# A hybrid attention kernel: side steps of the last three chunks placed by a table, and a power on GpSimd in the layer norms

### What is the reference?

```python
def reference(x, ...):
    # layer 0: group norm, full softmax attention per image (N = 4096, C = 128)
    h = group_norm(x); q, k, v = h @ Wq + bq, h @ Wk + bk, h @ Wv + bv
    x = x + softmax(q @ k.T * C ** -0.5) @ v @ Wo + bo
    # layer 1, on tokens t
    t = t + _L1_attn_ref(_ln_t(t), ...)      # windows of 256 with a halo, (q k') v, no softmax
    t = t + _L1_ffn_ref(_ln_t(t), ...)

def _L1_ffn_ref(x, router_w, router_b, expert_w, expert_b):
    router_probs = softmax(x @ router_w + router_b)
    top_p, top_i = top_k(router_probs, 2)
    top_p = top_p / sum(top_p)
    expert_out = einsum('bnd,edc->bnec', x, expert_w) + expert_b
    return einsum('bnk,bnkc->bnc', top_p, take(expert_out, top_i))

def _ln_t(v, eps=1e-5):
    return (v - mean(v)) / sqrt(var(v) + eps)
```

### What was edited?

Every side step gets an entry in a table, `STEPS`, of its lag and slot; the table repeats the places of before, and `CLOSER` gives other places to steps of the chunks 29, 30 and 31. The chunks 30 and 31 use the score banks, then idle, for logits and turned gates (`gate_bank`), and chunk 31 keeps its residual in `h` (`t1_of`). In every chunk the reciprocal root is now made on GpSimd alone: variance, power of -0.5, and one Newton step.

```diff
-        END = side_slot(NALL + 3) + 11
+        STEPS = {"residual": (1, 0), "turn0": (1, 1), "squares0": (1, 2), "norm0": (1, 3), "scale0": (1, 5), "back0": (1, 6),
+                 "pair0": (1, 7), "pair1": (1, 8), "queries": (1, 9), "block0": (1, 10), "block1": (1, 11),
+                 "sums": (2, 12), "attend": (2, 13), "turn1": (2, 15), "sums1": (3, 0), "mean1": (3, 0), "squares1": (3, 3),
+                 "norm1": (3, 5), "router": (3, 9), "logits": (3, 10), "compare": (3, 11), "weights": (3, 12),
+                 "parts": (3, 13), "gates": (3, 15), "store_gates": (3, 15), "bias": (4, 0), "result": (4, 9),
+                 "store": (4, 10)}
+        STEPS.update({f"spread{e}": (4, e) for e in range(E)})
+        STEPS.update({f"expert{e}": (4, e + 1) for e in range(E)})
+        LAST = NALL - 1
+        CLOSER = {LAST - 2: {"weights": (3, 13), "result": (4, 4), "store": (4, 5)},
+                  LAST - 1: {"sums": (2, 12), "attend": (2, 12), "turn1": (2, 13), "sums1": (2, 13), "mean1": (2, 13),
+                             "squares1": (2, 14), "norm1": (2, 15), "router": (3, 0), "logits": (3, 1), "compare": (3, 1),
+                             "weights": (3, 2), "parts": (3, 2), "gates": (3, 3), "store_gates": (3, 4), "bias": (3, 5),
+                             "result": (3, 13), "store": (3, 13)},
+                  LAST: {"sums": (1, 13), "attend": (1, 14), "turn1": (2, 0), "sums1": (2, 0), "mean1": (2, 0),
+                         "squares1": (2, 1), "norm1": (2, 3), "router": (2, 2), "logits": (2, 5), "compare": (2, 5),
+                         "weights": (2, 7), "parts": (2, 7), "gates": (2, 9), "store_gates": (2, 12), "bias": (2, 14),
+                         "result": (3, 6), "store": (3, 6)}}
+        CLOSER[LAST - 2].update({f"spread{e}": (4, (e + 2) // 2 if e else 0) for e in range(E)})
+        CLOSER[LAST - 2].update({f"expert{e}": (4, min((e + 3) // 2, 4)) for e in range(E)})
+        CLOSER[LAST - 1].update({f"spread{e}": (3, 5 + e) for e in range(E)})
+        CLOSER[LAST - 1].update({f"expert{e}": (3, 6 + e) for e in range(E)})
+        CLOSER[LAST].update({f"spread{e}": (2 + (14 + e) // SLOTS, (14 + e) % SLOTS) for e in range(E)})
+        CLOSER[LAST].update({f"expert{e}": (2 + (15 + e) // SLOTS, (15 + e) % SLOTS) for e in range(E)})
+        DUE = {}
+        for m in range(NALL):
+            for step in STEPS:
+                lag, j = CLOSER.get(m, {}).get(step, STEPS[step])
+                DUE.setdefault((m + lag, j), {}).setdefault(step, []).append(m)
+        END = side_slot(NALL + 2) + 7
...
+        def t1_of(m):
+            return t1[:, m % 2, :] if m < LAST else h[:, 0:T]
+        def gate_bank(m):
+            return ps2 if m < LAST - 1 else psS[:, m % 2, 0:T]
...
             def ln_rsqrt(k, m):
+                pool.wait_ge(squared[k], m + 1)
+                if k == 1 and m:
+                    pool.wait_ge(parted, m)
+                step, base = rsqrt_step[k], RSQRT_STEPS * m
+                var, square, half, scale = (rsm[k][:, i, :] for i in range(4))
+                nc.gpsimd.tensor_scalar(var, tsq[k][:, :], 1.0 / C, LN_EPS, ALU.mult, ALU.add).then_inc(step, 1)
+                pool.wait_ge(step, base + 1)
+                nc.gpsimd.tensor_tensor(scale, var, exponent[:, :], ALU.pow).then_inc(step, 1)
+                nc.gpsimd.tensor_scalar(half, var, -0.5, None, ALU.mult).then_inc(step, 1)
+                pool.wait_ge(step, base + 3)
+                nc.gpsimd.tensor_tensor(square, scale, scale, ALU.mult).then_inc(step, 1)
+                pool.wait_ge(step, base + 4)
+                nc.gpsimd.tensor_tensor(square, square, half, ALU.mult).then_inc(step, 1)
+                pool.wait_ge(step, base + 5)
+                nc.gpsimd.tensor_tensor(square, square, halves[:, :], ALU.add).then_inc(step, 1)
+                pool.wait_ge(step, base + 6)
+                nc.gpsimd.tensor_tensor(scale, scale, square, ALU.mult).then_inc(step, 1)
                 s = [rsm[k][:, i, :] for i in range(4)]
-                assert rsqrt_newton(nc.gpsimd, s, rsqrt_step[k], RSQRT_STEPS * m, 4, halves[:, :]) == RSQRT_STEPS
                 if k == 0:
                     pool.wait_ge(rsqrt_step[0], RSQRT_STEPS * (m + 1))
                     nc.gpsimd.tensor_tensor(noff[:, :], nmean[0][:, :], s[3], ALU.mult).then_inc(offset_made, 1)
...
-            def scale_window(m, tiles_added):
-                act.wait_ge(window_added, 2 * tiles_added)
+            def scale_window(m):
+                act.wait_ge(window_added, 2 * min(m + 2, NALL))
+                if m == LAST:
+                    act.wait_ge(attended, m)
...
             def store_gates(m):
...
+                if m >= LAST - 1:
+                    act.wait_ge(gate_spread, E * m)
+                nc.scalar.activation(gT[:, :], gate_bank(m)[:, 0:T // 2].bitcast(bf16), ACT.Copy).then_inc(gates_stored, 1)
...
-            def ln_seed(k, m):
-                dve.wait_ge(squared[k], m + 1)
-                if k == 1 and m:
-                    dve.wait_ge(parted, m)
-                s = [rsm[k][:, i, :] for i in range(4)]
-                v.tensor_scalar(s[0], tsq[k][:, :], 1.0 / C, LN_EPS, ALU.mult, ALU.add).then_inc(rsqrt_step[k], 1)
-                dve.wait_ge(rsqrt_step[k], RSQRT_STEPS * m + 1)
-                rsqrt_seed(v, s, rsqrt_step[k], RSQRT_STEPS * m, 1)
...
             def l1_attend(m):
                 pe.wait_ge(window_scaled, m + 1)
+                if m:
+                    pe.wait_ge(summed[1], m)
                 pe.wait_ge(l1_q_stored, m + 1)
...
             def router(m):
                 pe.wait_ge(t1_ready, m + 1)
                 pe.wait_ge(centred_stored, 3)
-                if m:
+                if m >= LAST - 1:
+                    pe.wait_ge(probs_made, SLOTS * NALL)
+                elif m:
                     pe.wait_ge(gated, E * m)
                 for u in range(4):
-                    last = mm(ps2[:, u * E:(u + 1) * E], t1[:, m % 2, u * P:(u + 1) * P], rw_s[:, :], start=True, stop=True)
+                    last = mm(gate_bank(m)[:, u * E:(u + 1) * E], t1_of(m)[:, u * P:(u + 1) * P], rw_s[:, :], start=True, stop=True)
                 last.then_inc(logits_made, 1)
...
             def expert_bias(m):
                 pe.wait_ge(gates_stored, m + 1)
                 pe.wait_ge(q_low, min(m + 6, NALL))
+                if m >= LAST - 2:
+                    pe.wait_ge(result_ready, m)
                 mm(ps1[:, :], eb_s[:, :], gT[:, :], start=True, stop=False)
             def spread_gate(m, e):
-                if e:
+                if m or e:
                     pe.wait_ge(gated, E * m + e)
+                pe.wait_ge(gates_stored, m + 1)
                 mm(ps2[:, :], sel[:, e, :], gT[:, :], start=True, stop=True).then_inc(gate_spread, 1)
```

More of the change, by code:

```diff
@@ L42, in conv_attn_hybrid_kernel @@
     RSQRT_SEED = float(0x5F3759DF)
-    RSQRT_STEPS = 16
+    RSQRT_STEPS = 7
     SETUP_STEPS, WEIGHT_STEPS = 26, 21
@@ L66, in conv_attn_hybrid_kernel @@
         halves = sb("halves", [P, 4])
+        exponent = sb("exponent", [P, 4])
         edges = sb("edges", [P, 2, 4])
@@ L236, in ring_slot @@
             return ((NB + 2) * (m // NCH) + 2 * (m % NCH) + i) % WR
-        def has(n, lag):
-            return lag <= n < NALL + lag
+        def t1_of(m):
+            return t1[:, m % 2, :] if m < LAST else h[:, 0:T]
+        def gate_bank(m):
+            return ps2 if m < LAST - 1 else psS[:, m % 2, 0:T]
         @block.sync
@@ L286, in _ @@
                 if slot in SIDE_AT:
-                    n, j = SIDE_AT[slot]
-                    if j == 10 and has(n, 4):
-                        store(n - 4)
+                    for m in DUE.get(SIDE_AT[slot], {}).get("store", []):
+                        store(m)
                 if slot in RESIDUAL_AT:
@@ L316, in _ @@
             nc.gpsimd.memset(ones, 1.0).then_inc(consts_made, 1)
+            nc.gpsimd.memset(exponent[:, :], -0.5)
             nc.gpsimd.memset(halves[:, :], 1.5).then_inc(consts_made, 1)
@@ L382, in gate_parts, with side @@
                 nc.gpsimd.tensor_tensor(part[2], gr[:, :, :, :], part[1], ALU.subtract).then_inc(parted, 1)
[L384 to L402, removed]
+            def side(due):
+                for m in due.get("residual", []):
+                    residual(m)
+                for m in due.get("turn0", []):
+                    ln_mean(0, m)
+                for m in due.get("norm0", []):
+                    ln_rsqrt(0, m)
+                for m in due.get("queries", []):
+                    mask_edges(m)
+                for m in due.get("mean1", []):
+                    ln_mean(1, m)
+                for m in due.get("norm1", []):
+                    ln_rsqrt(1, m)
+                for m in due.get("compare", []):
+                    break_ties(m)
+                for m in due.get("parts", []):
+                    gate_parts(m)
             pool.wait_ge(consts_loaded, CONSTS)
@@ L411, in _ @@
```

(89 more changed lines are left out.)

### What does the profiler show before the change?

The page is one execution under the profiler, slowest core; times in us unless marked ns, Lnnn a source line. Parts: engine busy times, 40 slices in busy tenths (PEclk is TensorE's granted clock), DMA queues, the critical chain, the costliest instruction groups (busy, mean ns, idle before and its releaser), DMA issues.

```text
span 2128.4 us, 34945 instructions
## 1 busy us (share of the span) xinstructions
PE 2008.4 (94%) x11815; PEld 1280.3 (60%) x11903; DVE 1804.1 (85%) x3204; ACT 1593.0 (75%) x3122; POOL 584.2 (27%) x1704
## 2 busy tenths in 40 slices
PE   4889999999999999999999999999999999999976
PEld 1555666655666666665666666666566666666642
DVE  4887898898898888898888998989889888889834
ACT  3887787778787778888678887877778777888720
POOL 0011132332223232332223332233223233223332
PEclk9999999999999999999999999999999999999997
DMA  2798887776788778887677888887768887778810
GB/s 69 143 174 160 155 161 154 148 140 124 140 154 147 150 153 154 150 157 136 124 138 150 157 154 160 155 147 139 122 128 154 149 150 141 152 150 152 161 23 15
DMA packets 1083173, 297.47 MB, mean 140 GB/s; under 512 B 1068156, under 2 KB 1070684, under 8 KB 1082996
## 3 DMA queue, kind: packets, MB, share of 16 engines
q1 hardware_dynamic: 1081268, 294.78, 74.1%
q10 hardware_dynamic: 1728, 0.46, 0.1%
HBM read 18.35 MB, written 8.39 MB: 13 GB/s over the span
## 4 chain that ended last, share of the span: by engine, by line
PE 47%; ACT 18%; DVE 17%; issue 12%; POOL 5%; DMA 1%; ACTq 0%; SPq 0%; DVEq 0%; POOLq 0%
PE psS L978 14%; DVE probs L724 7%; PE ps L1083 6%; ACT split L474 6%; ACT probs L463 5%; PE psO L996 5%; PE psO L998 5%; PE psO L997 5%; DVE split L734 3%; PE ps L1034 3%; PE ps L1024 2%; ACT xt L491 2%; ACT y L501 2%; POOL rsm L308 1%; DVE zg L832 1%
## 5 line engine op out<-in xcount | busy, mean ns | idle before, releaser
L463 ACT ACTIVATE probs<-psS,nb,sc 128x1024 f32<-128x1024 f32 x512 | 614.4, 1200 | 242.2 <-DVE probs L724 241.5
L734 DVE SCALAR_TENSOR_TENSOR split<-probs,weight,split 128x1024 f16<-128x1024 f32 x512 | 675.3, 1319 | 95.2 <-ACT split L474 88.6
L724 DVE TENSOR_SCALAR_CACHE_REDUCE probs<-psS,nsc 128x1024 bf16<-128x1024 f32 x512 | 655.0, 1279 | 79.1 <-PE psS L978 71.8
L474 ACT ACTIVATE split<-probs,weight 128x1024 f16<-128x1024 f32 x512 | 587.0, 1146 | 87.8 <-POOL weight L339 86.7
L996 PE MATMUL psO<-turned_p,vh 128*128 128x256 f16 x2048 | 559.1, 273 | 0.7 <-DMA turned_p<-split 0.6
L997 PE MATMUL psO<-turned_p,vh 128*128 128x256 f16 x2048 | 558.8, 273 | 0.0
L998 PE MATMUL psO<-turned_p,vl 128*128 128x256 f16 x2048 | 558.8, 273 | 0.0
L978 PE MATMUL psS<-kh,qh 128*128 128x512 f16 x1024 | 305.7, 380 | 11.6 <-ACT probs L463 7.3
L978 PE MATMUL psS<-kh,ql 128*128 128x512 f16 x1024 | 305.5, 380 | 0.0
L978 PE MATMUL psS<-kl,qh 128*128 128x512 f16 x1024 | 305.5, 380 | 0.0
L1083 PE MATMUL ps<-zg,ew_s 128*128 128x512 f32 x512 | 267.0, 604 | 11.5 <-DVE zg L832 9.1
(11 more groups left out here) (175 smaller groups left out, 2329.5 us busy)
## 6 DMA issues: line engine op xcount, KB each, us to landing
h<-x_in SPq DMA_DIRECT2D x32, 256.0 KB, 4.2
turned_p<-split SPq DMA_TRANSPOSE x512, 4.3
tt<-x_in SPq DMA_DIRECT2D x32, 256.0 KB, 3.7
out<-ob SPq DMA_DIRECT2D x32, 256.0 KB, 3.0
ew_s<-expert_w SPq DMA_DIRECT2D x1, 512.0 KB
wkv_s<-l_wkvT SPq DMA_DIRECT2D x1, 128.0 KB
bkv_s<-l_bkv_rows SPq DMA_DIRECT2D x1, 128.0 KB
turned_p<-c_sel SPq DMA_DIRECT2D x1, 96.0 KB
```

Of the source, the lines that this page charges most:

```text
L463: nc.scalar.activation(probs[:, k % RP, :], bank("scores", k), ACT.Exp, scale=sc[:, :], bias=nb[:, t % 2, g:g + 1], accum_out=rowsum[:, t ...
L474: nc.scalar.activation(split[:, k % RH, 0, :], probs[:, k % RP, :], ACT.Copy, scale=weight[:, t % 2, g:g + 1]).then_inc(high_split, 1)
L724: v.tensor_scalar(probs[:, k % RP, 0:KG // 2].bitcast(bf16), bank("scores", k), nsc[:, :], None, ALU.mult, ALU.min, accum_out=nb[:, t % 2, ...
L734: v.scalar_tensor_tensor(split[:, k % RH, 1, :], probs[:, k % RP, :], weight[:, t % 2, g:g + 1], split[:, k % RH, 0, :], ALU.mult, ALU.sub ...
```

### How long did it take before?

| | |
|---|---|
| time, median of 3 runs | 2132.92 us (2131.34 to 2133.2) |
| the profiled execution's own time | 2130.34 us |
| its span in the trace | 2128.4 us |
| TensorE (PE) busy | 2008.4 us, 94% |
| VectorE (DVE) busy | 1804.1 us, 85% |
| ScalarE (ACT) busy | 1593.0 us, 75% |
| GpSimd (POOL) busy | 584.2 us, 27% |

### What was expected?

TensorE was taken to bound almost all of the span, and a serial chain of gates and experts the tail; -17.8 + 4 + 3 - 5 - 4, about -20 us, gave 2113 us; predicted 2112 us, range 2104 to 2121.

### Faster or slower?

The edit saved 1.5% of the run time.

The changed kernel takes 2098.81 us (median of 4 runs, 2098.35 to 2100.96), the kernel before 2132.53 us (2131.34 to 2133.2 over the 4 runs beside them). The ratio is 0.9845, with a 95% interval of 0.9832 to 0.9857: 33.7 us less, where about 20 us less was forecast. The profiled execution has a span of 2096.7 us, 31.7 us less than the 2128.4 us of before.

A forecast was written before the change was run, and what follows sets the result against it.

The forecast's parts named there:

- The norms, sized at 4 us: Twelve Newton steps on GpSimd shrink to four and a power; shorter norms where TensorE waits for them save 4 us.
- is worth little: TensorE limits almost all of the span, busy 358.85 of 360 us from 1600 us; changed side steps there gain little.
- the way to a slower kernel: Power on GpSimd takes 10 us each, 64 calls delay softmax weights, 0.6 us lost a call: about 2150 us; slower: 0.05.
- 17.8 us of gates taken off the path: Tail: gates of chunks 30 and 31 run beside experts of 29 and 30, saving 9.0 and 8.8 us.
- 4 and 3 us given back: Tail: some 2 us lost at each of two joints between expert blocks; VectorE's in-order queue may cost 3 us more.
- 5 us from the clock: Tail: TensorE without gaps holds the full clock longer, experts costing 0.86 us instead of 1.71 us; 5 us saved by estimate.

### Why was the prediction wrong?

The direction was right and the size was not: 2112 us was forecast, 20 us less, with a range down to 2104 us, and 2098.81 us was measured, 33.7 us less. The main cause of what was missed is the new reciprocal root on GpSimd in the steady part (all that lies ahead of the last of the 32 chunks of layer 0): put alone into the kernel before, it took it from 2130.99 to 2114.98 us, and with two idle operations of 0.28 us added behind each first norm on GpSimd the time was 2131.23 us again. The other half, the new places of the side steps, took 15.1 us off when it was put in alone, close to the forecast for it.

- **The norms, sized at 4 us.** This is the step that failed: the prediction held that what the change does to the side steps in the steady part "is worth little" and counted 4 us for shorter norms. It rested on one window, 1600 to 1960 us, in which TensorE was busy 358.85 of 360 us. That window lies in the last image, where nothing of a next image is prepared, and there a chunk takes 59.9 us before and after alike. In the three images ahead of it an ordinary chunk took 60.4 us before and takes 59.9 us after. With the new norm alone the kernel took 16.0 us less, where 4 were counted; by the traces 14.7 us of it lie in the steady part and 1.2 us behind it.
- **The path of it.** The prediction saw that the softmax weights stand behind the norm in GpSimd's queue, but used it only for the way to a slower kernel. The same path was already too long in the kernel before: the weights came 4.7 us after their total, ScalarE's split (into halves of 16 bits) waited 2.13 us for them, VectorE's half of it 1.32 us, then came the statistics of the next image, and TensorE lost 0.47 us at the gate product of an expert, in 17 chunks. A chain 0.56 us shorter on GpSimd removed every one of these waits; made longer again by two idle operations it brought them back, with 0.60 us lost at each. GpSimd is busy 27% of the time; its share of busy time says nothing of this, the order of its queue does.
- **The rest of the steady part.** Of the 16 us, 3.6 us lie in the first chunks, where three waits of TensorE for the scaled first norm fell from 10.5 to 8.1 us. VectorE's four seed operations in each norm were worth 2 to 4 us, mostly at the ends of the images: with them put back into an unread tile, the last chunk began 2.7 us later, and the kernel took 4.4 us more by the medians.
- **The slow power.** The way to a slower kernel was a power of 10 us a call. It takes 1.04 us. From the end of the softmax's total to the weights, with the first norm between them on GpSimd and one operation drawn out from 0.20 us to some 1.2 us by VectorE in both kernels, it is 4.15 us with the power and was 4.71 us with VectorE's seed and three Newton steps.
- **The tail.** Behind the last chunk of layer 0 the side steps run alone. The sum for their new places was 17.8 us of gates taken off the path, 4 and 3 us given back, 5 us from the clock: 15.8 us. Put in alone they took 15.1 us off by the time, and 16.2 us off the stretch behind the first maximum of the last chunk. That the sum came out so close is in part luck, since its terms were off both ways.
- **The terms of the tail.** Without the gates and with the joints, 17.8 - 4 = 13.8 us were to be saved between the blocks of experts; from the last expert of a chunk to the first spread of the next it was 9.4 us twice and is 1.2 us twice (2068.17 to 2069.41 us and 2081.90 to 2083.14 us), so 16.3 us were saved. Gates beside the experts were to cost 3 us on VectorE. They cost 2.1 us in the block of chunk 30 (12.5 us against 10.4 us without gates, both at a granted clock of 1.00), and the block of chunk 29, at 0.76 and 0.79, took 14.9 us instead of 12.9 us, TensorE's own work for the router of chunk 30 included: some 4 us in sum. The clock was to give 5 us. The last block, the same work in both kernels, took 10.4 us at 1.00 instead of 13.1 us at 0.73, which is 2.7 us; before, TensorE had been busy for only 0.64 of the 7.1 us ahead of it, after for 10.46 of 13.8 us. Had the block of chunk 30 without gates taken 10.4 us at the full clock too, instead of its 11.9 us at 0.82, that would be 1.5 us more, 4.2 us in sum, by estimate.
- **Not settled.** One chunk of the profiled execution of the changed kernel, chunk 20, is 1.5 us longer than its neighbours, with one wait of 1.3 us for the residual on GpSimd that neither half of the change shows alone. It may be chance in that execution; its cause stays open. How the 16.2 us of the new places part into overlap and clock was read from the stages and not tried apart. That it is the softmax weights, and not another operation behind the norm in GpSimd's queue, through which the steady part is held up, is read from the timelines of one chunk.

### What carries over to other kernels?

A short step on an idle engine can set the time of the busiest one when something in the main pipeline stands behind it in the same queue: follow each repeated small wait back through every engine before calling a stage full, since here about 0.6 us a chunk on GpSimd moved the kernel by 16 us. Take the window for such a judgement from each kind of stage, the ones with the most side work first; the window of the last image had no preparation of a next one and hid what the three others lost. In a serial tail, work of the next item beside that of this one saves the stage, less what it costs where the two share a queue (2.1 us in one block here), and with shorter gaps on the matmul engine may save again by the clock.

### What did the runs show of the hardware?

A power of 128x4 elements on GpSimd took 1.04 us, five times a multiply of the same size (0.20 us).

In both kernels one of GpSimd's operations of 0.20 us in most norms takes 1.0 to 1.3 us. It is always one that starts while VectorE runs its split (two inputs in SBUF, 1.28 us), and it ends 0.05 to 0.10 us behind it. Of the 126 norm operations of the kernel before that overlap a split, the 61 that started after it were all drawn out so, and the 65 that started ahead of it or with it all took 0.20 us. Of those that ran beside nothing but VectorE's maximum, whose input lies in PSUM, none was. In the other order it is VectorE that is drawn out: 58 of its splits in the kernel before started while GpSimd ran a larger product (0.72 or 1.04 us each), and they took 1.45 to 2.08 us. That agrees with the Trainium skill, "SBUF — State Buffer", section "SBUF: two separate sides": the two engines share one pair of ports, which a VectorE operation with two SBUF inputs or the GpSimd operation holds for its whole length, whichever comes first. One case here does not agree: in the changed kernel 28 splits started during a power of 1.04 us, with 0.17 to 1.01 us of it left, and all took 1.28 us. The stretch of GpSimd's small operation costs the chain ahead of the weights about 1 us a chunk before and after alike, so it isn't part of the gain.
